# Target rows in two tables, own scores ahead of the merge, and a setup with fewer loads

**Profile.** One profiled execution on the slowest core, in us unless ns is written; L12 is line 12 of the kernel. 1 busy time (PEld: TensorE's weight loads), 2 busy tenths in 40 slices (PEclk: granted clock), 3 DMA queues, 4 the chain that ended last, 5 costly groups with the idle time before them and its releaser, 6 DMA issues. The chain is left out here.

```text
span 1853.3 us, 22333 instructions
## 1 busy us (share of the span) xinstructions
PE 754.4 (41%) x5773; PEld 482.6 (26%) x5773; DVE 1035.5 (56%) x2611; ACT 612.9 (33%) x1780; POOL 1105.6 (60%) x1019
## 2 busy tenths in 40 slices
PE   0044555544278888888544556663000000000000
PEld 0033444434234444443233445552000000000000
DVE  0265676676666666666323898983187794910000
ACT  0044555555356666666333344441000000000000
POOL 1047888888617776323257777502777772577776
PEclk9976665677599999999867778896555555555555
DMA  3796777677458998665277789979527637210000
GB/s 93 301 338 126 154 156 144 148 160 151 102 178 272 278 273 257 215 212 175 98 195 207 209 114 221 204 99 171 158 60 198 174 82 250 85 33 18 17 18 15
DMA packets 302149, 294.57 MB, mean 159 GB/s; under 512 B 186586, under 2 KB 227876, under 8 KB 300412
## 3 DMA queue, kind: packets, MB, share of 16 engines
q1 hardware_dynamic: 207394, 151.78, 31.6%
q10 hardware_dynamic: 41242, 104.35, 16.0%
q0 software_dynamic: 53440, 37.62, 14.2%
HBM read 143.98 MB, written 151.82 MB: 160 GB/s over the span
## 5 line engine op out<-in xcount | busy, mean ns | idle before, releaser
L846 POOL DMA_INDIRECT agg_tables<-tot_agg,idx_agg x196 | 316.7, 1616 | 160.6 <-DVE idx_agg L663 88.3
L1041 POOL DMA_INDIRECT ring_mlp<-node_table,dtile_dense x196 | 198.3, 1012 | 234.0 <-issue 186.9
L1303 POOL DMA_INDIRECT out_dram<-S_layers,rowidx_all x196 | 192.3, 981 | 107.6 <-issue 62.1
L1292 POOL DMA_INDIRECT F_layers<-node_table,idx_layers x196 | 200.2, 1021 | 85.2 <-issue 59.4
L1274 POOL DMA_INDIRECT F_layers<-node_table,src_all x196 | 185.0, 944 | 59.7 <-issue 59.7
L1066 PE MATMUL ps_h_mlp<-hxT_mlp,w_dense 128*128 128x512 f32 x392 | 192.0, 613 | 3.9 <-ACT hid_mlp L935 3.9
L761 PE MATMUL ps_n_agg<-lo_agg,hi_agg 128*128 128x392 bf16 x196 | 66.1, 486 | 221.2 <-DVE lo_agg L706 215.3
L1358 PE MATMUL ps_m_layers<-ident_all,m_layers 128*128 128x128 f32 x4 | 1.2, 388 | 331.8 <-DVE m_layers L1507 331.8
L935 ACT ACTIVATE hid_mlp<-ps_h_mlp,hbias_dense 128x512 f32<-128x512 f32 x196 | 124.8, 682 | 33.8 <-PE ps_h_mlp L1066 28.6
L821 ACT ACTIVATE square_agg<-xs_agg,negmean_dense 128x64 f32<-128x64 f32 x392 | 130.6, 337 | 0.0
L1423 ACT ACTIVATE sc_layers<-sc_layers 128x96 f32<-128x96 f32 (+2 forms) x10 | 2.7, 269 | 371.1 <-DVE sc_layers L1512 371.1
(11 more groups left out here) (267 smaller groups left out, 1883.7 us busy)
## 6 DMA issues: line engine op xcount, KB each, us to landing
agg_tables<-zero_early ACTq DMA_DIRECT2D x48, 544.0 KB, 6.5
node_table<-zero_early SPq DMA_DIRECT2D x48, 528.0 KB
node_table<-row_mlp ACTq DMA_DIRECT2D x48, 528.0 KB, 5.4
ag_mlp<-agg_tables ACTq DMA_DIRECT2D x48, 512.0 KB, 4.4
dh_layers<-node_table SPq DMA_DIRECT2D x96, 256.0 KB, 4.8
own_rows<-ring_mlp SPq DMA_DIRECT2D x49, 264.0 KB, 5.4
node_table<-lin_layers SPq DMA_DIRECT2D x48, 264.0 KB
lin_layers<-node_table SPq DMA_DIRECT2D x48, 264.0 KB, 3.6
```

The lines of the kernel that those rows point to most:

```text
L846: nc.gpsimd.indirect_dma_start(out=W["sums"], out_offset=bass.IndirectOffsetOnAxis(ap=idx[:, b, i:i + 1], axis=0), in_=tot[:, b, i], in_of ...
L1041: nc.gpsimd.indirect_dma_start(out=ring[:, slot, i, :], out_offset=None, in_=W["tab1"], in_offset=bass.IndirectOffsetOnAxis(ap=con["dtile" ...
L1292: nc.gpsimd.indirect_dma_start(out=F[:, c, :], out_offset=None, in_=W["tab2"], in_offset=bass.IndirectOffsetOnAxis(ap=idx2[:, c:c + 1], ax ...
L1303: nc.gpsimd.indirect_dma_start(out=W["out"], out_offset=bass.IndirectOffsetOnAxis(ap=con["rowidx"][:, c:c + 1], axis=0), in_=S[:, c, 0:D], ...
```

**Old kernel.**

| what | us |
|---|---|
| median of three runs | 1851.92 |
| lowest to highest | 1851.89 to 1854.61 |
| the profiled execution | 1855.13 |
| its span in the trace | 1853.3 |
| VectorE busy | 1035.5 (56%) |
| GpSimd busy | 1105.6 (60%) |
| TensorE busy | 754.4 (41%) |

**Computes.**

```python
agg = segment_sum(edge_attr, src, 50000)
x = x + mlp(concat([relu(layernorm(x)), agg, u[0]]))       # 144 -> 256 -> 64
h = relu(layernorm(x))
def gat(x, W, a_src, a_dst, b):                            # self loops appended to src, dst
    h = x @ W
    e = leaky_relu((h @ a_src)[src] + (h @ a_dst)[dst], 0.2)
    w = exp(e - segment_max(e, dst)[dst])
    alpha = w / (segment_sum(w, dst)[dst] + 1e-16)
    return segment_sum(alpha[:, None] * h[src], dst) + b
out = x + gat(relu(gat(h, *layer1)), *layer2)
```

**Modification.** The copies of the sorted keys get padding to 25,088 entries, so `setup` reads each table in one transfer; it has 8 key loads in place of 18, and the 16-bit copy of the sources is made and stored in `order_edges`. Ten instead of six of the first table's 24 zero stores are issued there. The products of small weights move from `setup` to the end of `sum_edges`, and the second table's zero stores move behind the other ScalarE work of a group. In `mlp` each target row is stored in two pieces, to `own_h` (66 floats) and `own_x` (64 floats). In `layers`, `S` keeps the first piece only and is loaded for all five parts at the start; VectorE computes the own scores of all parts before the first part's merge; the second piece is loaded in the second attention layer.

```diff
@@ -45,7 +45,8 @@
 LASTE = E - (GROUPS - 1) * GE
 PADROW = N + GE
 ZERO_DMAS = 24
-EARLY_ZEROS = 6
+EARLY_ZEROS = 10
+EDGE_LOADS = 8
 AGG_ROWS = -(-(PADROW + 1) // (P * ZERO_DMAS)) * P * ZERO_DMAS
 ZERO_ROWS = AGG_ROWS // (P * ZERO_DMAS)
 SKIP = 1 << 16
...
@@ -174,11 +178,15 @@
                          W["dst"][EC:FULLP * EC].rearrange("(p c) -> p c", c=EC)[:, 0:1]).then_inc(keys_in, 16)
             sp.dma_start(key_i[FULLP - 1:FULLP, EC:EC + 1],
                          W["dst"][FULLP * EC:FULLP * EC + 1].rearrange("(p c) -> p c", p=1)).then_inc(keys_in, 16)
-            for name in ("dst", "src"):
-                sp.dma_start(W[f"{name}_ordered"][0:FULLP * EC].rearrange("(p c) -> p c", c=EC),
-                             W[name][0:FULLP * EC].rearrange("(p c) -> p c", c=EC)).then_inc(copied, 16)
-                sp.dma_start(W[f"{name}_ordered"][FULLP * EC:E].rearrange("(p c) -> p c", p=1),
-                             W[name][FULLP * EC:E].rearrange("(p c) -> p c", p=1)).then_inc(copied, 16)
+            sp.dma_start(srcr[0:FULLP, :], W["src"][0:FULLP * EC].rearrange("(p c) -> p c", c=EC)).then_inc(raw_in, 16)
+            sp.dma_start(srcr[FULLP:FULLP + 1, 0:RESTC],
+                         W["src"][FULLP * EC:E].rearrange("(p c) -> p c", p=1)).then_inc(raw_in, 16)
+            for name, tile in (("dst", key_i), ("src", src_i)):
+                sp.dma_start(W[f"{name}_ordered"][0:E].rearrange("(p c) -> p c", c=200),
+                             W[name][0:E].rearrange("(p c) -> p c", c=200)).then_inc(copied, 16)
+                sp.dma_start(W[f"{name}_ordered"][E:E2].rearrange("(p c) -> p c", p=1), tile[FULLP:FULLP + 1, RESTC:EC]).then_inc(copied, 16)
+            sp.wait_ge(src_packed, 1)
+            sp.dma_start(W["src16"].rearrange("(p c) -> p c", p=P), src_h[:]).then_inc(src16_saved, 16)
             sp.wait_ge(copied, 16 * 4)
             sp.wait_ge(flag_set, 1)
             unordered = sp.value_load(flag[0:1, 0:1], min_val=0, max_val=P)
@@ -194,6 +202,7 @@
                         sp.wait_ge(row_filled, 1)
                         n = E - first
                     sp.dma_start(row_i[:, 0:n], W["dst"][first:first + n].partition_broadcast(P)).then_inc(row_in, 16)
+            sp.wait_ge(src16_saved, 16)
 
         @block.scalar
         def _(act):
...
@@ -221,11 +230,13 @@
             nc.vector.tensor_reduce(anyfall[:], falls[:], AX.X, ALU.max).then_inc(falls_found, 1)
             dve.wait_ge(falls_summed, 1)
             nc.vector.tensor_copy(flag[:], ps_f[0:1, 0:1]).then_inc(flag_set, 1)
+            dve.wait_ge(raw_in, 16 * 2)
+            nc.vector.tensor_copy(src_h[:], srcr[:]).then_inc(src_packed, 1)
             dve.wait_ge(flag_set, 1)
             unordered = dve.value_load(flag[0:1, 0:1], min_val=0, max_val=P)
             with dve.If(unordered > 0):
                 dve.wait_ge(half_set, 1)
-                dve.wait_ge(filled, 3)
...
@@ -348,17 +349,13 @@
             nc.gpsimd.memset(con["bd2"][:], 0.0).then_inc(filled, 1)
 
             nc.gpsimd.memset(di[:], N).then_inc(filled, 1)
-            nc.gpsimd.memset(srcg[:], 0).then_inc(filled, 1)
-            nc.gpsimd.memset(con["dstg"][:], 0).then_inc(filled, 1)
-            nc.gpsimd.memset(srcr[:], PADROW).then_inc(filled, 1)
             nc.gpsimd.memset(dtile[:], 0).then_inc(filled, 1)
-            nc.gpsimd.memset(srcc[:], PADROW).then_inc(filled, 1)
             nc.gpsimd.iota(io392[:], pattern=[[1, J * CHUNKS]], base=0, channel_multiplier=0).then_inc(filled, 1)
             nc.gpsimd.iota(dumi[:], pattern=[[0, GROUPS], [P, GT]], base=N, channel_multiplier=1).then_inc(filled, 1)
             nc.gpsimd.iota(piota[:], pattern=[[0, 1]], base=0, channel_multiplier=1).then_inc(filled, 1)
             nc.gpsimd.iota(nodei[:], pattern=[[CH, CHUNKS], [1, J]], base=0, channel_multiplier=J).then_inc(filled, 1)
             nc.gpsimd.iota(edgei[:], pattern=[[1, EC]], base=0, channel_multiplier=EC).then_inc(filled, 1)
-            pool.wait_ge(filled, 14)
+            pool.wait_ge(filled, 10)
             nc.gpsimd.affine_select(out=con["ident"][:], in_=ones[:], compare_op=ALU.is_equal, fill=0.0, base=0,
                                     pattern=[[1, P]], channel_multiplier=-1).then_inc(pooled, 1)
             nc.gpsimd.affine_select(out=con["later"][:], in_=ones[:], compare_op=ALU.is_gt, fill=0.0, base=0,
@@ -380,39 +377,19 @@
                 sp.dma_start(dst, src).then_inc(loaded, 16)
 
 
-            sp.wait_ge(filled, 9)
-            main = (GROUPS - 1) * GE
-            src_g = W["src"][0:main].rearrange("(g p i) -> p g i", p=P, i=GT)
-            sp.dma_start(srcc[:, 0:(GROUPS - 1) * GT].rearrange("p (g i) -> p g i", i=GT), src_g).then_inc(edge_loaded, 16)
-            sp.dma_start(srcc[0:LASTE // GT, (GROUPS - 1) * GT:],
-                         W["src"][main:E].rearrange("(p i) -> p i", i=GT)).then_inc(edge_loaded, 16)
-            sp.dma_start(di[0:FULLP, 1:EC + 1], W["dst_ordered"][0:FULLP * EC].rearrange("(p c) -> p c", c=EC)).then_inc(edge_loaded, 16)
-            sp.dma_start(di[FULLP:FULLP + 1, 1:RESTC + 1],
-                         W["dst_ordered"][FULLP * EC:E].rearrange("(p c) -> p c", p=1)).then_inc(edge_loaded, 16)
-
...
+                         W["src16"].rearrange("(g p i) -> p g i", p=P, i=GT)).then_inc(edge_loaded, 16)
+            sp.dma_start(di[:, 1:EC + 1], dst_rows).then_inc(edge_loaded, 16)
+
+            sp.dma_start(di[1:P, 0:1], dst_rows[0:P - 1, EC - 1:EC]).then_inc(edge_loaded, 16)
+            sp.dma_start(di[0:P - 1, EC + 1:EC + 2], dst_rows[1:P, 0:1]).then_inc(edge_loaded, 16)
+            sp.dma_start(srcg[:], W["src_ordered"].rearrange("(p c) -> p c", c=EC)).then_inc(edge_loaded, 16)
             sp.dma_start(dtile[:, 0, :], W["dst_ordered"][0:P * P].rearrange("(i p) -> i p", p=P)).then_inc(edge_loaded, 16)
-            sp.dma_start(dtile[0:E // P - P, 1, :],
-                         W["dst_ordered"][P * P:E // P * P].rearrange("(i p) -> i p", p=P)).then_inc(edge_loaded, 16)
-            sp.dma_start(dtile[E // P - P:E // P - P + 1, 1, 0:E % P],
-                         W["dst_ordered"][E // P * P:E].rearrange("(i p) -> i p", i=1)).then_inc(edge_loaded, 16)
-            sp.dma_start(last_key[:, 0:GROUPS - 1],
-                         W["dst_ordered"][0:(GROUPS - 1) * GE].rearrange("(g e) -> g e", e=GE)[:, GE - 1:GE].rearrange(
-                             "g o -> o g")).then_inc(edge_loaded, 16)
...
+            sp.dma_start(dtile[0:EC - P, 1, :], W["dst_ordered"][P * P:E2].rearrange("(i p) -> i p", p=P)).then_inc(edge_loaded, 16)
+            sp.dma_start(last_key[:], W["dst_ordered"].rearrange("(g e) -> g e", e=GE)[:, GE - 1:GE].rearrange(
+                "g o -> o g")).then_inc(edge_loaded, 16)
             load(con["w1"][:], W["W1"][0:P, :])
             load(w1u[:], W["W1"][P:P + 16, :])
             load(u0[:], W["u"][0:1, :].rearrange("a c -> c a"))
...
-            mm.then_inc(pe_step, 1)
-            pe.wait_ge(act_step, 2)
-            for k in range(2):
-                nc.tensor.matmul(ps_a[:, k * D:k * D + D], av[:, 0, k:k + 1].to_broadcast([D, P]), wT[:, 0, 0:D],
-                                 start=True, stop=True)
-            nc.tensor.matmul(ps_a[:, 2 * D:2 * D + 2], wT[:, 1, :], av[:, 1, :], start=True, stop=True).then_inc(pe_step, 1)
-
...
             nc.tensor.matmul(ps_f[:, 0:P], q[:, 0, EC - 1:EC].to_broadcast([P, P]), con["ident"][:],
                              start=True, stop=True).then_inc(pe_step, 1)
-
-        @block.scalar
...
-            act.wait_ge(pe_step, 2)
-            nc.scalar.copy(wT[:].rearrange("p l k -> p (l k)"), ps_w[0:D, 0:2 * P]).then_inc(act_step, 1)
-            act.wait_ge(pe_step, 3)
-            nc.scalar.copy(con["arow"][:].rearrange("p k f -> p (k f)"), ps_a[:, 0:2 * D])
-            for h in range(2):
-                ins = nc.scalar.copy(con["bd2"][D * h:D * h + D, ROW * h + D:ROW * h + ROW],
-                                     ps_a[D * h:D * h + D, 2 * D:2 * D + 2])
-            ins.then_inc(act_step, 1)
...
@@ -492,10 +437,10 @@
                 ins.then_inc(dve_step, 1)
                 dve.wait_ge(dve_step, count[0])
 
-            dve.wait_ge(edge_loaded, 16 * 18)
+            dve.wait_ge(edge_loaded, 16 * EDGE_LOADS)
             dve.wait_ge(pooled, 10)
-            nc.vector.tensor_copy(src_h[:], srcr[:]).then_inc(src_packed, 1)
-            nc.vector.tensor_copy(dtf[:], dtile[:]).then_inc(tiles_cast, 1)
+            nc.vector.tensor_scalar(dtf[:], dtile[:], float(N - 1), None, ALU.min).then_inc(tiles_cast, 1)
+            link(nc.vector.tensor_copy(con["dstg"][:], di[:, 1:2]))
...
@@ -778,6 +728,17 @@
                                                   start=(j == 0 and v == 0), stop=(j == GT - 1 and v == 2))
                 mm.then_inc(summed, 1)
             groups(pe, body)
+            pe.wait_ge(con["loaded"], 16 * 22)
+            for m in range(2):
```

(126 more changed lines are left out.)

48 lines of the change are left out of this document (13 added, 35 removed).

**Predicted.** The prediction took the setup's waits for key and weight loads, and VectorE from the first attention layer's fourth part on, as setting the end. Sum: 1852 - 24 - 14 + 2 = 1816 us, range 1797 to 1834.

**Effect.** New time over old: 0.9775, so faster.

The changed kernel took 1812.26 us (1807.66 to 1813.69) against 1853.06 us of the kernel before (its three runs and a fourth), a ratio of 0.9775 with a 95% interval of 0.9755 to 0.9795. The profiled execution's span fell from 1853.3 to 1810.8 us, by 42.5.

What follows compares the result with a forecast made beforehand.

Steps and rivals of the forecast that it cites:

- 24 us off in the setup: Setup: keys there near 33 us, VectorE done by 46, SyncE's weight loads by 52; 24 us off, passed into summing.
- 14 off in the first attention layer: First attention layer: own scores moved to idle time and edge stores run together; 14 us for the whole.
- 2 lost elsewhere: MLP's doubled stores and the residual loads: both put at 0 to 4 us, entered as +2 in the sum.
- the number of key loads: Setup: 8 loads for 18 help bring the keys near 33 us, where VectorE had waited until 48.26.
- the length of the store issues: First attention layer: SyncE spends about 15 us on a part's edge stores in small pieces; narrow S makes these run together.
- The weight products: Setup: VectorE waits 17.49 us for TensorE, which stood behind weight loads; products moved away, VectorE is done by 46.
- where about 5 were forecast: Setup: the first barrier comes some 5 us later for the four extra zero stores.
- The moved scores: First attention layer: no gain in the third part; own scores take 10 us in the fourth, some 6 in the fifth.
- the idle time ahead of the first part: First attention layer: the fourth and fifth parts' own scores, 10 and some 6 us, both lie in this idle time.
- The residual loads: They fit into VectorE's waits for gathers; put, like the doubled stores, at 0 to 4 us.
- the doubled row stores: MLP: two stores per group double the ring's transfers, but TensorE and ScalarE set the period; 0 to 4 us.
- The early load of all target rows: Slower case: with doubled ring stores, holds up last gathers and first node loads over 45 us, about 1860; slower, chance 0.04.

**Why the prediction was right, and where its steps were not.**

The forecast was 1816 us, from 24 us off in the setup, 14 off in the first attention layer and 2 lost elsewhere; measured were 1812.26 us. The trace has 26 us won ahead of the attention layers, 25.7 in the first of them and 9.2 lost in the second. So the total came out well partly by luck: the layer gave 11.7 us more than forecast, and 7.2 of these went in a loss that was put at 2. Two reasons that the forecast gave, the number of key loads and the length of the store issues, were not the right ones.

**The main cause of the outcome is the setup.** With only the setup's and the summing stage's side of the change the kernel took 1829.8 us, 23.0 less than the kernel before beside it, of 40.8 in all. The forecast said that the keys would be there near 33 us, VectorE done by 46, SyncE by 52, and 24 us won; the trace has 33.20, 45.98, 54.81 and 23.2 us at the start of the summing stage, growing to 26 at its first scatter. The likely source of those 3 us is the zero stores moved behind ScalarE's other work: VectorE's waits for ScalarE ahead of that scatter add up to 11.9 us before (8.98 of it behind eight zero stores) and 8.6 after. No run tried this alone.

**The reason given for it, 8 loads instead of 18, was wrong for the larger part.** With 18 key loads in the changed kernel, divided into 127 rows and one row as before, the summing stage started 18.8 us later; with the same 18 loads and bytes divided at row 112 only 4.4 us later. So about 14 us are the price of the shape. Before, every table of 25,000 keys at 196 per partition filled 127 partitions and part of one more; the padding to 128 full rows is what helped most, and the smaller number of loads (and of bytes, for two tables were read twice with 18) gave the 4.4. In the queue a pair of loads of 127 rows and one held SyncE for 4.5 us, a pair of 112 and 16 rows for 0.89. The Trainium skill's page "DMA: Bandwidth & Descriptors" (section "Why a DMA increments its semaphore by 16 and not by 1") says that a transfer is spread over the largest number of DMA engines up to 16 that divides the slowest dimension of both its sides, and lists 128 rows with 16 engines and 127 with one. The runs agree: while the loads of 127 rows ran, SyncE's queue used 7.2% of the time of 16 engines, about one engine's worth; with the division at row 112 it used 39.5%. In the kernel before, from 30 to 45 us of the setup, it used 8.6%.

**The weight products** were seen rightly: put back into the setup, they delayed the summing stage by 8.7 us, through the same chain as before (last weight load, TensorE, VectorE, which waited 17.74 us). The 18.8 and the 8.7 together exceed the 23.2 won because the change also pays: the first stage ends 3.3 us later (its successor's first instruction at 20.50 and not 17.16), where about 5 were forecast. ScalarE's queue issues the ten early zero stores until 19.90 there, and had issued six by 13.82 before; no run tried them alone. That leaves 24.2 against 23.2.

**The moved scores** were sized at 10 us for the fourth part and 6 for the last, and nothing for the first three. That is nearly what happened: the third part just waited longer for its gathers (18.21 us instead of 4.36), and with the scores put back into the parts the fourth part's scans came 9.7 us later, the last part's 13.0, and the kernel took 1824.67 us. The last part adds 3.3 and not 6, since VectorE also waits there for ScalarE's exponentials (3.56 us with the scores put back, 6.58 in the changed kernel): from the fourth part on VectorE was not the only limit. Nor do the scores fit into the idle time ahead of the first part, as the forecast had it: that part began 73.4 us after the layers' start and not 62.9. The second part's wait for gathers took this up.

**The first attention layer was the mis-sized term, through its narrow S.** The forecast read the 15 us that SyncE's queue spends on a part's edge stores as their cost. It is not: after the change such a stretch still lasts 13.65 us (15.62 before), since the issues follow ScalarE's pace. The cost lay in the transfers behind: with pieces of 264 bytes the DMA engines were busy for 0.94 of the time from the third part on, with the pieces run together for 0.49, at 153 and 151 GB/s; edge stores landed in 10.5 us and then in 2.1, and the last store ahead of the second layer in 8.7 and then 1.8. With S padded by two floats, and nothing else changed, the kernel took 1831.33 us, the DMA engines were busy for 0.87 of the same stretch, and edge stores landed in 9.9 us. The layer gave 25.7 us where 14 were forecast.

**The moved scores and the narrow S do not simply add.** From the start of the attention layers to the second layer's first gather, the kernel before took 338.87 us, and 335.05 with its layers unchanged behind the new setup; the change takes 313.14, without the moved scores 326.01, without the narrow rows 334.71. Scores alone thus gain 4 us at most, since VectorE then waits for ScalarE (13.39 us in the last part), which waits for stores; narrow rows alone gain 9 to 13; both gain 22 to 26.

**The residual loads** (of each target row's second piece) were put, with the doubled row stores, at 0 to 4 us lost. The row stores cost nothing that shows: from the summing stage's first load to the attention layers the change took 861.37 us, and 863.34 with whole rows stored. The early load of all target rows, which the forecast named as the way to a slower kernel, did not hold up the gathers either: the third part began 183.0 us after the layers' start, 183.4 before. The residual loads cost most of the 9.2 us lost between the second layer's first gather and the first scatter of results. The forecast had them hidden in VectorE's waits for gathers. The first two are, and the fifth costs nothing that shows; the third and the fourth were issued near the end of a batch of output rows, and the batch's last row then waited 4.87 and 4.48 us for its output store. With all five loads issued ahead of the first batch these waits were 1.20 and 2.58 us, the kernel took 1805.54 us, and that stretch 306.81 us, where the kernel before took 305.09 and the changed one 314.27.

**What to carry to other kernels.**

Look at the shape of a transfer before its number or bytes: where a queue stands still for microseconds behind a load of a few ten KB, see whether its rows fall just short of 128, and pad the table in memory to 128 full rows. Full rows are not enough by themselves: in the changed kernel the queue still stood 6.09 us behind a load of 128 rows in pieces of 8 bytes, which no run here changed. A tile that is stored often should have rows just as wide as what is stored, so that neighbours run together; read the gain from the landing times and the DMA engines' busy share, not from the length of the issuing stretch. Work moved off one engine pays only as far as the next wait: here the moved scores gained little without the faster stores. A load that an idle stretch is to hide must also be issued in it.

**What the runs showed of the hardware.**

- A queue's later transfers are held up by earlier small pieces: a 33 KB store took 8.7 us to land behind edge rows in pieces of 264 bytes and 1.8 us behind pieces that ran together; with S padded again it took 6.3. The Trainium skill's page "DMA: Bandwidth & Descriptors" (section "Specifications") asks for at least 512 bytes per transfer for line rate; the busy share of 0.94 against 0.49 at 153 and 151 GB/s agrees with it.
- A load's shape also sets how long the issuing queue stands still: 4.5 us against 0.89 us in SyncE's queue for the same 98 KB, in a stretch in which ScalarE's queue issued nothing. At 4.5 us that is 22 GB/s. The Trainium skill's page "DMA: Bandwidth & Descriptors" (section "Specifications") gives about 27 GiB/s for one engine, which is 29 GB/s; the measured rate lies below it.
- A load of 1.5 MB (8.7 us to landing) in SyncE's queue delayed 256 KB output stores in ScalarE's queue by 2 to 4 us (waits of 4.87 and 4.48 us, and of 1.20 and 2.58 for the same rows with the load moved away).
